# Two orders of work in a graph network kernel: segment stages in two TensorE runs, later score stages with columns ahead of rows

**Profiler page.** One profiled execution on the slowest core, in us unless ns is written; L12 is line 12 of the kernel. 1 busy time (PEld: TensorE's weight loads), 2 busy tenths in 40 slices (PEclk: granted clock), 3 DMA queues, 4 the chain that ended last, 5 costly groups with the idle time before them and its releaser, 6 DMA issues. The chain is left out here.

```text
span 10179.9 us, 754656 instructions
## 1 busy us (share of the span) xinstructions
PE 8154.1 (80%) x306604; PEld 7655.5 (75%) x306604; DVE 7937.5 (78%) x13926; ACT 3110.9 (31%) x6110; POOL 3621.2 (36%) x4194
## 2 busy tenths in 40 slices
PE   0112259999997999899997999899997999869996
PEld 0112158888886888799997888789997888768885
DVE  9997279999996777777777777777777777777775
ACT  0110046666663333300002333310001333333331
POOL 0002500000005777300003777510001777657772
PEclk9755578999888999999998999999998999989996
DMA  1000147777774555466665555466665555445552
GB/s 27 0 0 14 33 155 241 240 240 240 239 238 134 156 156 156 134 209 210 210 208 154 158 157 157 128 201 209 209 211 166 157 158 157 135 128 156 156 156 67
DMA packets 983352, 1593.44 MB, mean 157 GB/s; under 512 B 249462, under 2 KB 732602, under 8 KB 982878
## 3 DMA queue, kind: packets, MB, share of 16 engines
q1 hardware_dynamic: 954104, 1563.61, 50.5%
q0 software_dynamic: 29152, 28.55, 1.1%
HBM read 1308.71 MB, written 283.01 MB: 156 GB/s over the span
## 5 line engine op out<-in xcount | busy, mean ns | idle before, releaser
L1055 PE MATMUL bank<-tab,extra 128*64 128x64 bf16 x201684 | 3992.0, 197 | 561.6 <-issue 286.6
L1055 PEld LDWEIGHTS bank<-tab,extra 128*64 128x64 fp8e4 x201684 | 3740.6, 113 | 784.0 <-issue 741.0
L742 POOL TENSOR_TENSOR planes<-planes 128x448 f32<-128x448 f32 (+1 forms) x2744 | 2595.4, 948 | 1022.8 <-DVE planes L1840 928.1
L1185 PE MATMUL bank<-planes,extra 128*64 128x192 bf16 x39200 | 2144.0, 249 | 69.6 <-POOL planes L742 35.5
L910 ACT CAST bank<-planes 128x448 f32<-128x448 bf16 (+1 forms) x2744 | 1471.7, 545 | 2328.0 <-DVE planes L1833 2325.0
L1840 DVE TENSOR_TENSOR planes<-planes,bank 128x448 f32<-128x448 f32 (+1 forms) x2744 | 1706.9, 622 | 220.3 <-ACT bank L910 177.1
L1833 DVE TENSOR_TENSOR planes<-bank,mask_all 128x448 f32<-128x448 f32 (+2 forms) x2744 | 1665.0, 618 | 194.8 <-PE bank L1055 89.4
L1185 PEld LDWEIGHTS bank<-planes,extra 128*64 128x64 fp8e4 x39200 | 1689.2, 108 | 152.4 <-issue 88.5
L672 POOL DMA_INDIRECT xg<-q_table,ixb x294 | 278.1, 946 | 3733.2 <-ACT ixb L840 2195.0
L1078 PE MATMUL bank<-plb,extra 128*128 128x64 bf16 x44100 | 1577.8, 196 | 15.8 <-ACT plb L875 9.6
L1713 DVE SCALAR_TENSOR_TENSOR extra<-bank,a2w 128x448 f32<-128x448 f32 (+1 forms) x2058 | 1262.1, 629 | 340.8 <-PE bank L1078 269.9
(11 more groups left out here) (245 smaller groups left out, 4574.2 us busy)
## 6 DMA issues: line engine op xcount, KB each, us to landing
extra<-one_hots SPq DMA_DIRECT2D x1372, 352.0 KB, 3.0
extra<-one_hots SPq DMA_DIRECT2D x2156, 224.0 KB, 2.9
extra<-one_hots SPq DMA_DIRECT2D x588, 208.0 KB
one_hots<-extra SPq DMA_DIRECT2D x490, 224.0 KB, 3.7
one_hots<-extra SPq DMA_DIRECT2D x294, 352.0 KB, 3.4
work<-slot_rows_cols SPq DMA_DIRECT2D x196, 352.0 KB, 4.8
work<-slot_rows_cols SPq DMA_DIRECT2D x294, 224.0 KB, 4.8
work<-slot_rows_cols SPq DMA_DIRECT2D x98, 208.0 KB, 4.8
```

What stands on the lines that cost most here:

```text
L742: nc.gpsimd.tensor_tensor(tiles(yrl[:, 2, a * C:b * C]), tiles(yrl[:, 1, a * C:b * C]), upper[:, 1, a:b, :], ALU.subtract).then_inc(low_re ...
L1055: mm = pe.matmul(bank[half * S:(half + 1) * S, i * C:(i + 1) * C], oct_[:, k * P + half * S:k * P + (half + 1) * S], tab[:, at:at + C], st ...
L1185: mm = pe.matmul(sum_bank[lo:lo + S, 0:NPL * C], orr[:, k * P + lo:k * P + lo + S], upper[:, :, k, :], start=(k == 0), stop=(k == TT - 1))
```

**Starting point.**

| | before |
|---|---|
| median of three runs | 10186.3 us (10184.27 to 10188.35) |
| profiled execution | 10181.65 us, span 10179.9 us |
| TensorE matmul busy | 8154.1 us (80%) |
| VectorE busy | 7937.5 us (78%) |
| GpSimd busy | 3621.2 us (36%) |
| ScalarE busy | 3110.9 us (31%) |
| L1055, `cols` matmuls | 201684, 3992.0 us |
| L1185, `scatter` matmuls | 39200, 2144.0 us |
| L1078, `rows` matmuls | 44100, 1577.8 us |

**Computes.**

```python
for l in range(3):
    f1 = relu(x[row] @ nb_W[l] + nb_b[l])
    f2 = relu(x[col] @ self_W[l] + self_b[l])
    h = relu(concat([f1, f2]) @ att1_W[l] + att1_b[l])
    log_alpha = (h @ att2_W[l] + att2_b[l])[:, 0]                   # score stage, per edge
    mask = clip(sigmoid(log_alpha) * 1.5 - 0.45, 0, 1)
    d = clip((segment_sum(mask, row) + 1e-6) ** -0.5, 0, 10)
    x = segment_sum((mask * d[row] * d[col])[:, None] * x[col], row)   # segment stage
    out = out + x
# then layernorm(x + out), and once more a segment stage with weights from the degrees
```

**Modification.** In the later score stages TensorE does `cols` of all seven groups, then `rows` of all seven, where before it did them in three portions; the load of the third piece of columns moves ahead of the first piece of rows. In the segment stages a block is `cols` 0 to 2, the scatters 3 to 6 of the block before, `cols` 3 to 6, then scatters 0 to 2 of this block; before, scatters stood singly or in pairs between the columns. On VectorE `sums` of the block before moves from ahead of `weighted` of group 2 to behind `weighted` of group 3. The loads of the segment stages swap two places. The work itself, in operations and sizes, is the same.

```diff
--- before.py
+++ after.py
@@ -551,14 +551,12 @@
                             load_oct(R, i)
                             load_ort(R, i)
                         return
-                    for i in range(2):
+                    for i in range(3):
                         wait_alone(sp, q_done, n * 3 + (i - 2))
                         load_oct(R, i)
                     wait_alone(sp, z_ps, t * NG + LAST[0])
                     load_ort(R, 0)
                     rows_again(sp.snap(n - 1), sp.snap(R - 1))
-                    wait_alone(sp, q_done, n * 3)
-                    load_oct(R, 2)
                     for i in range(1, 3):
                         wait_alone(sp, z_ps, t * NG + LAST[i])
                         load_ort(R, i)
@@ -577,10 +575,10 @@
                         load_or(R, 0)
                         return
                     before = sp.snap(R - 1)
+                    wait_alone(sp, z_ps, t * NG + LAST[0])
+                    load_oct(R, 0)
                     wait_alone(sp, sc_ps, m * NG + (LAST[1] - NG))
                     load_or(before, 1)
-                    wait_alone(sp, z_ps, t * NG + LAST[0])
-                    load_oct(R, 0)
                     wait_alone(sp, sc_ps, m * NG)
                     load_or(before, 2)
                     for i in range(1, 3):
@@ -1108,17 +1106,14 @@
                     if not late:
                         wait_alone(pe, tab_ready, value(pe, layer * (2 * NG) + g + 1))
 
-                TOGETHER = (((0, 1, 2), (0, 1)), ((3, 4), (2, 3)), ((5, 6), (4, 5, 6)))
-
                 def block_of_rows(t, n, R, late):
-                    for of_cols, of_rows in TOGETHER:
-                        for g in of_cols:
-                            table_part(g, late)
-                            cols_of(t, g)
-                        for g in of_rows:
-                            rows(n, g)
-                            if g == 2 and late:
-                                row_sums(value(pe, n - 1), value(pe, t - 1))
+                    for g in range(NG):
+                        table_part(g, late)
+                        cols_of(t, g)
+                    for g in range(NG):
+                        rows(n, g)
+                        if g == 2 and late:
+                            row_sums(value(pe, n - 1), value(pe, t - 1))
 
                 def first_block_of_rows(t, n, R, late):
                     def columns_of(*gs):
@@ -1186,20 +1181,20 @@
                                            start=(k == 0), stop=(k == TT - 1))
                     mm.then_inc(sc_ps, 1)
 
-                BEFORE = ((3,), (4, 5), (6,), (), (), (), ())
+                AT_ONCE = 3
 
                 def block_of_rows(t, m, R, late):
                     for g in range(NG):
                         if not late:
                             wait_alone(pe, tab_ready, value(pe, k * NG + g + 1))
                         cols(t, g).then_inc(z_ps, 1)
-                        if g >= 4:
-                            scatter(t, m, g - 4)
-                        if late:
-                            for before in BEFORE[g]:
+                        if g == AT_ONCE - 1 and late:
+                            for before in range(AT_ONCE, NG):
                                 scatter(value(pe, t - 1), value(pe, m - 1), before)
+                    for g in range(AT_ONCE):
+                        scatter(t, m, g)
                 over_rows(pe, t0, layer * NB, block_of_rows)
-                for g in range(NG - 4, NG):
+                for g in range(AT_ONCE, NG):
                     scatter(value(pe, t0 + NB - 1), value(pe, layer * NB + NB - 1), g)
 
             def slow_segments(layer, first):
@@ -1847,9 +1842,9 @@
 
                 def block_of_rows(t, m, R, late):
                     for g in range(NG):
-                        if g == 2 and late:
+                        weighted(t, m, R, g)
+                        if g == 3 and late:
                             sums(value(dve, m - 1), value(dve, R - 1))
-                        weighted(t, m, R, g)
                         if g:
                             rest(m, g - 1)
                     rest(m, NG - 1)
```

**After the run.** Change in run time: -4.6%.

The changed kernel takes 9720.6 us (9715.4 to 9725.2, 8 runs) against 10186.6 us for the kernel before (8 runs): ratio 0.9541, 95% interval 0.9531 to 0.9552. That is 466 us faster, more than twice the 211 us that were forecast, and outside the range.

What follows compares the result with a forecast made beforehand. The prediction took TensorE to bound the kernel where the change acts. It summed 196 us from segment stages and 20 us from score stages to 216 us, about 9970 us, and predicted 9975 us, range 9890 to 10130 us.

Steps and rivals of the forecast that it cites:

- Which engine sets the pace: Score and segment stages: TensorE bounds both at full clock, busy 675 and 661 of 700 us.
- The chain over the sum in the segment stages: Segment stages: VectorE's late sum delays GpSimd's low planes, so TensorE waits before group 1's scatter; 0.25 us read, as much estimated.
- The segment term as a whole: Segment stages: the new order saves 0.5 us a block over 392 blocks, 196 us.
- The score stages: Later score stages: two fewer alternations of columns and rows save 0.1 us a block at a guess, 20 us.
- The case against: Score stages: if the pause ends a fixed time after the loop's start, TensorE waits 0.8 us longer a block, +157 us.
- The 38 ns that the forecast gave a row matmul: Score stages: a run of 21 row matmuls takes 0.79 us, 38 ns each.

**Why the prediction was wrong.**

**The main cause.** The kernel gained 466 us, most of it because a pause of TensorE that a gather brings on is now hidden. Each block has one gather that GpSimd issues as an indirect DMA. After its start TensorE gets no new instructions for a while: wherever a hole followed a single gather, TensorE went on 1.3 us after the gather's start. In the old segment order this fell among column matmuls (the lookups, 17 ns each) and cost 0.80 us a block: with the gathers left out the old order's block fell from 10.54 to 9.74 us. In the new order it falls under a run of 56 scatters (the sums, 43 ns each) and costs nothing: 9.30 us with the gathers and 9.30 us without. So of the 1.24 us that a segment block gained (10.54 to 9.30 us), 0.80 us are the hidden pause (392 blocks, 314 us) and 0.44 us (172 us) the order itself; the score blocks, which grew by 0.12 us, gave 24 us back. That the gather is the cause was shown from the other side too: a second gather, issued 1.3 us after the first, so that its pause fell among columns, cost 1.31 us a block and undid the gain.

**Which engine sets the pace: right.** TensorE was said to bound both stages at the full clock; after the change it is idle for 1.8 us of a 700 us segment window, and in a score window for 47 us, 31 us of them with no releaser in the profile.

**The chain over the sum in the segment stages: the wait was right, half of its size a guess.** The forecast said that VectorE's late sum delays the products, so that TensorE waits ahead of a scatter; it gave their earlier coming 0.5 us a block, 0.25 us of them read from the trace and as much again estimated. Without the gathers, where the pause is out of play, the new order gains 9.74 - 9.30 = 0.44 us. About 0.25 us of it is the wait that was read: ahead of the scatter of group 1, 42 columns take 0.91 us, and 0.66 us elsewhere in that block. With VectorE's sum alone moved, that wait was gone (0.65 us). What the other 0.2 us are was not shown, so that the guess came out near is luck. All products were there before their scatters: no run of TensorE in the new block has idle time ahead of it. The scatters of groups 0 to 2 do not start some 2.5 us later, as was said: counted from the first columns of the block, that of group 0 starts 7.4 us after them instead of 6.9, and those of groups 1 and 2 start earlier than before. And the sum's new place on VectorE is no gain by itself; with the old order of TensorE it made the block 10.91 us and the kernel 1.25% slower, since the scatter of group 0 then waited 0.91 us for the sum to empty the bank.

**The segment term as a whole: the step that failed.** The forecast summed a segment block from the chain alone and put 0.5 us where 1.24 us came: the pause behind the gather, 0.80 us a block, had no term. The row that showed it was in the timeline of before: a third column group of 1.42 us, with 0.44 us of idle time in its middle put down to issue. A pause of which the profile names no releaser was left out of the sum as if it stayed wherever the order was changed.

**The score stages: wrong in sign.** A gain of 0.1 us a block, called a guess, was forecast for fewer changes between columns and rows, and the block went from 11.80 to 11.92 us. The longer runs are worth more than was said: without the gathers the block goes from 11.38 to 10.93 us, 0.45 us less. But the pause costs 0.42 us in the old order and 0.99 us in the new, where 294 column matmuls stand in a row and the hole comes behind 230 of them. The case against, as the prediction put it, saw that this pause could grow, and by 0.8 us; it grew by 0.57 us, and the reason given, a fixed time after the loop's start, was wrong. With the loop untouched and the gather left out the pause was gone, and with the gather's issue held back until row matmuls ran, the hole moved with it and the kernel took 0.9412 of the time before, against 0.9541 for the change as it was made. The 38 ns that the forecast gave a row matmul are a busy time; from start to start 66 of them take 2.06 us in the changed kernel, 31 ns each. Nothing in the sum rested on it.

**Why slow matmuls hide it.** The end of the pause hardly moves: in the old segment order, in the new score order and with the gather held back until row matmuls ran, TensorE goes on 1.30 to 1.31 us after the gather's start. What moves is how long it still has work. The reading that fits is that TensorE's sequencer runs ahead of the array, so that a pause in it is lost only once what it has put in the queue is used up: of the 1.3 us, 0.99 us are lost among columns of 17 ns, 0.36 us (0.99 less the 0.63 won back) among row matmuls and row sums of 25 to 31 ns, and nothing among scatters of 43 ns. The lead itself was not measured. The Trainium skill, TensorE: Matmul & The Clock Gate, opening table, gives the engine's queue as 64 instructions deep, with weight loads pulled ahead; 32 pairs would, as an estimate from that page and the rates here, last 1.4 us among scatters and 0.55 us among columns. The order of the three measured losses agrees with it, the size less well: if the pause began with the gather, 0.55 us of lead would leave 0.75 us to be lost among columns, where 0.99 us were. No run here counted the queue.

**What stays open.** Why a gather stops TensorE's instructions was not found, nor what ends the pause after 1.3 us. Nothing in the profile points to the loading of instructions: the page after counts 60 packets on the instruction queue in the whole execution, as many as before and as many as in the kernels without the gathers.

```profile
q8 instruction: 60, 0.98, 0.0%
```

**What to carry to other kernels.**

Idle time that is put down to issue and stands in the middle of a run of matmuls, not ahead of it, is worth a look at what the other engines issue in that microsecond; if it follows a GpSimd gather, the gather can be moved, or matmuls that are long for an instruction can be put where it falls. When an order of work is changed, ask for each such pause where it will fall next: the same pause was hidden in one stage and more than doubled in the other. A buffer that a moved operation empties has to be checked for who fills it next, before the move is priced alone.

**What was not expected of the hardware.**

- One indirect DMA of 128 rows of 256 bytes, 0.95 to 0.98 us of GpSimd's time, cost TensorE between nothing and 0.99 us a block, by what TensorE was running: 378 us of 10202 us in the kernel before, with no line of the profile's page naming it as a cause. Wherever a hole followed a single gather in the blocks read, TensorE went on 1.3 us after the gather's start.
- Two gathers 1.28 us apart cost 1.31 us a block where the first alone cost nothing.
